# A graph kernel's sorted edges in windows of four gathers instead of two, with sort entries at two places in each step

## The diff under test

A window holds four gathers (512 edges), so that there are 391 windows (125 and 266) and 487 steps (173 and 314). The ring holds 4 windows, as many tiles as before, and SyncE frees the window one place back. Each step has two places for the entries of the sorts on VectorE and ScalarE, one before the comparison and one after it. The ring of one-hots also has 4 places of twice the size.

```diff
-    WIN = 2
+    WIN = 4
     G = WIN * P
-    RING = 8
+    RING = 4
     PRING = 3
     ROWS_RING = 16
-    RELEASE = 5
+    RELEASE = 1
...
+        HALVES = 2
...
                 if entry[0] == "turn":
                     where.append((at, net, ("begin", *entry[1:])))
-                    at += 1
+                    at += HALVES
                     where.append((at, net, ("end", *entry[1:])))
                 else:
                     if entry[0] == "flags":
-                        at += 4
+                        at += 4 * HALVES
...
-        SIDE = place(second, RING, C_STEPS[0] - 20)
-        SIDE += place(route, SIDE[-1][0] + 2, STEPS - 24)
-        DVE_AT, PE_AT, ACT_AT = ([[] for _ in range(STEPS)] for _ in range(3))
+        SIDE = place(second, HALVES * RING, HALVES * (C_STEPS[0] - 16))
+        SIDE += place(route, SIDE[-1][0] + 2 * HALVES, HALVES * (STEPS - 20))
+        PE_AT = [[] for _ in range(STEPS)]
+        DVE_AT, ACT_AT = ([[] for _ in range(HALVES * STEPS)] for _ in range(2))
...
             if entry[0] in ("begin", "lay"):
-                PE_AT[at - 3].append((net, entry))
+                PE_AT[at // HALVES - 3].append((net, entry))
             if entry[0] in ("begin", "save"):
-                ACT_AT[at + 1].append((net, entry))
+                ACT_AT[at + HALVES].append((net, entry))
...
             def note_window(i, j):
-                sp.wait_ge(rows_in[j], 32 * i + 32)
+                sp.wait_ge(rows_in[j], 16 * WIN * i + 16 * WIN)
...
+            for k in range(STEPS):
+                digits = digits_of(k)
+                side_work(HALVES * k)
                 if k + AHEAD < STEPS:
                     rows_of_step(k + AHEAD)
-                for q in digits_of(k):
+                for q in digits[:len(digits) // 2]:
+                    digit(q)
+                side_work(HALVES * k + 1)
+                for q in digits[len(digits) // 2:]:
                     digit(q)
...
+            for k in range(STEPS):
+                side_work(HALVES * k)
+                spread(k)
+                side_work(HALVES * k + 1)
                 if k - PRING > STEP_FROM[1]:
                     block_stats(k - PRING - 1)
-                spread(k)
                 if k >= PRING:
                     add_step(k - PRING)
```

More of the change, by code:

```diff
@@ L235, in gnn_ffn_kernel @@
         yst = mid[:, :].rearrange("p (s n c) -> p s n c", s=2, n=CHT)
-        step_iota = sb("step_iota", [P, C_STEPS[1]])
+        step_iota = sb("step_iota", [P, max(C_STEPS[1], 4 * P)])
         xn = flat[:, 0:4 * D].rearrange("p (u c) -> p u c", u=2)
@@ L643, in _ @@
                            allow_small_or_imprecise_dtypes=True).then_inc(consts, 1)
-            nc.gpsimd.iota(step_iota[:, :], [[1, C_STEPS[1]]], base=0, channel_multiplier=0,
+            nc.gpsimd.iota(step_iota[:, 0:C_STEPS[1]], [[1, C_STEPS[1]]], base=0, channel_multiplier=0,
                            allow_small_or_imprecise_dtypes=True).then_inc(consts, 1)
@@ L850, in _, with side_work @@
                 rows_of_step(k)
-            for k in range(STEPS):
-                for net, entry in ACT_AT[k]:
+            def side_work(at):
+                for net, entry in ACT_AT[at]:
                     if entry[0] == "save":
@@ L1473, in _, with side_work @@
             done(V.tensor_tensor(own, own, over_features(std[:, :]), ALU.mult))
-            for k in range(STEPS):
-                for net, entry in DVE_AT[k]:
+            def side_work(at):
+                for net, entry in DVE_AT[at]:
                     kind = entry[0]
```

## What the kernel has to compute

```python
def _L0_gnn_ref(x, edge_index, W, b):
    h = jnp.einsum('nd,od->no', x, W) + b
    row, col = (edge_index[0], edge_index[1])
    msgs = h[col]
    out = jax.ops.segment_sum(msgs, row, num_segments=h.shape[0])
    return out
...
edge_index = jnp.stack([src, dst])
x = x + _L0_gnn_ref(_layernorm(x, axis=-1), edge_index, L0_gnn_W, L0_gnn_b)
```

## Where the time went without the edit

| | |
|---|---|
| median of 3 runs | 3733.0 us (3729.0 to 3733.98) |
| the profiled execution | 3730.54 us, span 3728.8 us |
| TensorE busy, granted clock | 2503.6 us (67%), 0.844 |
| VectorE busy | 2056.9 us (55%) |
| ScalarE busy | 1425.6 us (38%) |
| GpSimd busy | 2631.8 us (71%) |
| gathers of h (L686) | 1564, from 207.4 to 2200.1 us |
| steps | 878 (298 and 580) |
| windows | 782 (250 and 532) |

### Profiler output for the unedited kernel

How to read it: one execution, slowest core, us unless ns; L and a number is a source line. 1 busy time by engine, 2 the same in 40 slices (tenths; PEclk the granted TensorE clock), 3 DMA queues, 4 the chain that set the end, 5 groups by cost and what they waited for, 6 DMA issues and landing times.

```text
span 3728.8 us, 50331 instructions
## 1 busy us (share of the span) xinstructions
PE 2503.6 (67%) x8581; PEld 1545.5 (41%) x8581; DVE 2056.9 (55%) x5714; ACT 1425.6 (38%) x4241; POOL 2631.8 (71%) x2760
## 2 busy tenths in 40 slices
PE   3776667676676766766766668766657676657555
PEld 2444444444444444444444435433334343334334
DVE  8767778787767677777767653323232322222236
ACT  5257566654444444444444313222122222122223
POOL 3467667777777777777777767777777777777760
PEclk8878888889888888788888878988889898889878
DMA  4134333334444444444444442221112221112146
GB/s 158 47 105 115 107 105 108 109 107 116 116 115 116 116 115 116 115 116 116 116 115 116 125 122 73 50 46 44 40 40 45 44 46 40 44 35 50 40 135 236
DMA packets 183450, 346.82 MB, mean 93 GB/s; under 512 B 50076, under 2 KB 115813, under 8 KB 183248
## 3 DMA queue, kind: packets, MB, share of 16 engines
q0 software_dynamic: 111008, 238.19, 25.6%
q1 hardware_dynamic: 70976, 105.23, 7.9%
q10 hardware_dynamic: 1264, 1.11, 0.1%
HBM read 284.17 MB, written 60.17 MB: 92 GB/s over the span
## 4 chain that ended last, share of the span: by engine, by line
POOL 38%; DMA 23%; issue 18%; DVE 8%; PE 7%; SPq 4%; ACT 1%; DVEq 1%; POOLq 0%; ACTq 0%
POOL big L701 27%; DMA gathered<-h_d,big 22%; POOL gathered L686 10%; PE ps L1040 4%; SPq L534 4%; DVE big L1463 1%; PE ps L961 1%; DVE big L1152 1%; DVE big L1153 1%; ACT junk L762 1%; DMA weights<-y_d 1%; PE ps L1117 1%; PE ps L985 1%; DVE big L1192 1%; PE ps L983 1%
## 5 line engine op out<-in xcount | busy, mean ns | idle before, releaser
L686 POOL DMA_INDIRECT gathered<-h_d,big x1564 | 1484.1, 949 | 521.7 <-issue 285.7
L1040 PE MATMUL ps<-gathered,mid 128*128 x3512 | 1270.7, 498 | 537.0 <-SPq L531 324.2
L701 POOL DMA_INDIRECT big<-tab_d,big x1073 | 1019.1, 950 | 327.0 <-issue 327.0
L1040 PEld LDWEIGHTS ps<-gathered,mid 128*128 128x128 f32 x3512 | 723.9, 228 | 906.7 <-issue 777.0
L1078 PE MATMUL ps<-late,weights 128*128 128x512 f32 (+1 forms) x832 | 406.9, 640 | 391.3 <-ACT gathered L887 384.8
L1463 DVE TENSOR_TENSOR big<-big,ps 128x280 f32 x878 | 387.7, 442 | 406.6 <-PE ps L1040 391.7
L751 ACT ACTIVATE ps<-big 128x576 f32<-128x576 f32 (+3 forms) x342 | 222.2, 650 | 690.4 <-DVEq L1503 612.5
L1586 DVE COPY big<-edge_idx 128x30 int32 x33 | 6.9, 208 | 801.2 <-DMA big<-tab_d,big 801.2
L1440 DVE SCALAR_TENSOR_TENSOR mid<-ps,big,step_rows 128x256 f32<-128x256 f32 x878 | 415.0, 473 | 38.2 <-DVE big L1153 23.4
L1078 PEld LDWEIGHTS ps<-late,weights 128*128 128x128 f32 x832 | 165.5, 214 | 609.5 <-ACT gathered L887 415.2
L1087 PE MATMUL ps<-weights,gathered 128*128 128x256 f32 x1568 | 391.6, 393 | 39.1 <-ACT gathered L887 39.1
(11 more groups left out here) (303 smaller groups left out, 1953.7 us busy)
## 6 DMA issues: line engine op xcount, KB each, us to landing
gathered<-h_d,big POOLq DMA_INDIRECT x1564
y_d<-mid SPq DMA_DIRECT2D x48, 512.0 KB, 2.8
big<-tab_d,big POOLq DMA_INDIRECT x1073, 2.3
sums_d<-big SPq DMA_DIRECT2D x35, 360.0 KB, 2.3
weights<-y_d SPq DMA_DIRECT2D x12, 1024.0 KB, 9.7
h_d<-gathered SPq DMA_DIRECT2D x25, 280.0 KB, 2.2
xT_d<-gathered SPq DMA_DIRECT2D x25, 256.0 KB, 2.0
big<-in_x SPq DMA_DIRECT2D x3, 2048.0 KB, 10.3
```

The costliest lines, as they stand in the source:

```text
L686: nc.gpsimd.indirect_dma_start(gathered[:, n % RING, t, :], None, h_d[:, :], bass.IndirectOffsetOnAxis(ap=tile_cols[c][:, at:at + 1], axis ...
L701: nc.gpsimd.indirect_dma_start(edge_ring[:, g, q, :], None, tab_d[:, :], bass.IndirectOffsetOnAxis(ap=gat_slot[:, g, q:q + 1], axis=0)).th ...
L1040: last = nc.tensor.matmul(ps_step[k % PRING], onehot[:, k % RING, t, :], flat[:, bass.ds(slot + t * DX, DX)], start=(t == 0), stop=(t == W ...
```

## Expected

The prediction took the gathers, one per 1.25 us, to bound the edge stage. It summed 3733 - 18 (first chunk) + 4 (second chunk) + 3 (drain) = 3722 us, 8 in 10 between 3694 and 3764.

## Measured

New time over old: 1.0093, so slower.

With the change the kernel takes 3767.0 us (median; 3762.35 to 3769.89) against 3731.9 us for the kernel before, timed beside it. The ratio is 1.0093, with a 95% interval of 1.0077 to 1.0109: about 35 us slower. The span of the profiled execution is 3768.1 us.

A forecast was written before the change was run, and what follows sets the result against it.

The forecast's parts named there:

- The gathers set the pace at 1.25 us each: Edge stage: gathers start one per 1.25 us, the queue's pace; about 40 us are lost, nearly all in the first chunk.
- VectorE gets lighter: First chunk: 298 comparisons and additions become 173, 512 columns taking about 0.75 us; VectorE's 273 us become about 205.
- The products of four tiles cost TensorE 16% more: First chunk, 313 to 870 us: 16% more gather products; their 336 us become about 375 if longer runs save start-up.
- 4.5 us of work per four gathers: First chunk: TensorE forecast to be busy about 4.5 us per four gathers after the change.
- TensorE's idle time for turns and additions: First chunk, per four gathers: 1.6 us falls to about 0.6, with VectorE lighter and three PSUM buffers lasting twice as long.
- 5.15: First chunk: forecast us per four gathers, against 5.33 before; a gain of about 18 us over the chunk.
- The strongest other way: First chunk: TensorE becomes the limit, turn waits near 70 us, slots freed late; about 3765 us; slower overall had 0.31.
- The second chunk even: Second chunk: 8% more products on TensorE, yet it stays at the gathers' pace, give or take 4 us.
- the drain 3 us longer: End of the edge stage: the last window of four costs about 3 us more in the drain.

## Review

### Why the prediction was wrong

It said 3722 us, in a range of 3694 to 3764, with faster the likeliest; measured were 3767 us. Its steps, one by one:

- *The gathers set the pace at 1.25 us each, and only the first chunk can change.* Right. After 907 us both kernels issue 480 gathers in 600 us; before that 453 became 424. The last gather starts at 2235.2 us instead of 2200.1.
- *VectorE gets lighter: a comparison of 512 columns takes about 0.75 us.* Right: 747 ns, and VectorE's busy time from 307 to 907 us fell from 459 to 394 us.
- *The products of four tiles cost TensorE 16% more, a little less through longer runs.* The direction was right, the size too high. Eight matmul records take 2.13 us where four took 1.21, both at the higher clock; per gather, product time rose from 357.2/453 = 0.79 us to 346.3/424 = 0.82 us, under 4%, and that at a lower clock. The prediction's 4.5 us of work per four gathers were too high from the start: the times of single groups overlap on TensorE, and their sum in 313 to 870 us, 428 us of work and 166 us of idle time, is more than the 557 us that the stretch lasts. Counted without overlap TensorE was busy 411.15/113.25 = 3.63 us per four gathers before and 399.05/106 = 3.76 us after.
- *TensorE's idle time for turns and additions falls from 1.6 to 0.6 us per four gathers, as VectorE is lighter and three PSUM buffers last twice as long.* This step failed. From 307 to 907 us it was (113.0 + 73.1)/113.25 = 1.64 us and became (51.9 + 143.8)/106 = 1.85 us. The half on products came true: 1.00 us fell to 0.49. The half on turns went the other way, from 0.65 to 1.36 us. With 3.76 us of work that is 5.61 of the 5.66 us per four gathers that were measured, where 5.15 were forecast.
- *The strongest other way: 3765 us, with turn waits near 70 us and slots freed late.* Its time was right, partly by luck. It named the turn waits, but as staying, and they doubled, to 144 us; and freeing the slots in coarse units cost the kernel before 7 us by itself.
- *The second chunk even, the drain 3 us longer.* Right: from 907 us to its end the stage kept the pace, and from the start of the last gather to the first one of the next stage it is 18.3 us in place of 15.8.

The main cause, shown by the runs: TensorE works its program in order, and the program put the transposes of each turn three steps ahead of VectorE's place for them. TensorE therefore stopped at each turn until VectorE had caught up. In the kernel before, VectorE had at most one sort entry, one comparison and one addition per step to do until then, and TensorE stood 3 us or so; in the changed kernel it had up to two entries and a comparison of twice the width in each step, and TensorE stood some 6.5 us at each of 22 turns, 143.8 us in all from 307 to 907 us, where it had been 73.1 us over 23 turns. In the same time VectorE ran out of products to add (136.3 us of waits for them, 90.1 before), and GpSimd out of free slots: beyond its usual 0.3 us per gather it lost 68 us, and 33 us before. Moving only TensorE's turns, and the few table products placed like them, from three to two steps ahead brought the changed kernel from 3767.0 to 3698.0 us and the kernel before from 3735.2 us, timed beside it, to 3697.3 us. With that the window size makes no difference that shows, as both issue their gathers at GpSimd's own pace.

The argument that a buffer of three steps "lasts twice as long" was the trap. A lead or a lag that is counted in steps grows with the step. For the additions that helped, as TensorE could run further ahead: with the turns two steps ahead in both, TensorE waited 62.7 us for them with the short steps and 6.9 us with the long ones. For the turns it hurt, as a fixed number of steps of order between two engines became a longer time to wait. The waits of 69 us before transposes were in the rows that the prediction read, and it let them shrink with VectorE's total load. What sets them is not that total but the work that VectorE still has before it, in order, up to the turn when TensorE has made its last products ahead of the transposes: at one turn of the changed kernel, from 600.1 to 605.4 us, two entries, two comparisons and the additions between them.

That the stop gets longer because of the length of a step with two entries in it is read from the timeline and from the kernel before with only the two places per step added (3743.1 us; 77 us of waits before transposes, not 144). Which part is due to the entries and which to the wider comparison was not taken apart. Nor was a third part: the program rounds a turn's step down, so that a turn at the second place of its step has TensorE three steps and that step's comparison ahead of it.

The page "Perfetto Trace Analysis" of the Trainium skill, section "Optimization Strategy", says that a gap repeating in the same way on the engine that should be saturated can mean too few buffers for the next tile. Here the gaps on GpSimd repeat so (24 stops of 3.1 us on average), and they do end with a freed slot. But with the turns moved from three to two steps ahead the buffers stayed as many and the waits for a slot went from 75.5 to 0.3 us, so in this case the measurement puts them down to the order of the work on another engine.

### What to carry to other kernels

When the work per step is doubled, list every distance that is counted in steps, and ask of each whether it is slack, which grows, or an order between two engines, at which one stops, and which grows as well. Work that an engine can do only once another has reached a place belongs in its program as late as its user allows: two steps ahead instead of three was worth 38 us with the short steps and 69 us with the long ones, and one step ahead gave no more with the long ones (3698.9 us). And where the engine that sets the pace waits for a free buffer, follow the wait back to the engine that stood still: here freeing in coarser units cost 7 us, and taking away the stop gave 38 or 69.

### What the runs showed of the hardware

A stop of TensorE here costs more than its length, since the granted clock falls to the lower of its two levels, 1.2 GHz. After a wait of 8.94 us in the changed kernel the nine transposes of a turn and the first few of the next eight product records ran at that level, and the eight after them at the higher one:

```profile
578.79 2.46 PE L993 MATMUL ps<-ident,big 128*128 128x128 f32 x9 [8.94 <-DVEq L1215]
581.04 2.83 PE L1050 MATMUL ps<-gathered,mid 128*128 x8
583.71 0.25 PE L1056 MATMUL ps<-oh_hi,oh_lo 128*128 128x64 bf16 x3
583.80 2.13 PE L1050 MATMUL ps<-gathered,mid 128*128 x8
```

The granted clock of the same two stretches was 0.55 of full speed and then 1.00 (the number behind the busy times):

```profile
579.00:583.00 4.00, 4.00 (x14) 3.06 (x14) 0.45 (x1) 0.76 (x4) 0.00 (x0) 0.55 0.01 4
584.00:590.00 6.00, 6.00 (x32) 4.62 (x32) 4.38 (x9) 3.87 (x11) 4.60 (x5) 1.00 0.34 89
```

With the turns two steps ahead, nine such transposes after a wait of 0.27 us took 1.45 us:

```profile
356.71 1.45 PE L993 MATMUL ps<-ident,big 128*128 128x128 f32 x9 [0.27 <-DVEq L1215]
```

The shorter stops of the kernel before cost clock too: after its wait of 2.89 us nine such transposes took 2.46 us as well. From 307 to 907 us the granted clock was 0.89 in the kernel before, 0.83 in the changed kernel and 0.89 with the turns two steps ahead, where TensorE was busier (435 against 399 us). How much of the 35 us is the clock and how much the standing was not taken apart. The page "TensorE: Matmul & The Clock Gate" of the Trainium skill describes this in its section "HAM oscillation — how this bites in real kernels": in the kernel measured there, waits for a DMA between bursts of matmuls set the clock back, so that each burst starts at half rate. The trace agrees, for a wait on VectorE, with 2.46 against 1.45 us for the same nine transposes.
